# A graph layer on one core: ternary scale moved behind the attention pairs, routing inside projection steps, x loaded first, and last rows transposed in float32

### What is the reference?

```python
xn = layernorm(x)
# graph attention: z = xn W; scores el[src] + er[dst], softmax per dst over the edges, sum of alpha * z[src]
# linear attention: q, k = elu(.) + 1; (q (k^T v)) / (q sum(k)); then @ w_o
x = x + gnn(xn, W, a_l, a_r, src, dst) + mix(xn, w_qkv, w_o)
y = layernorm(x)
w_scale = mean(abs(weight))
q_weight = sign(weight) * (abs(weight) > 0.5 * w_scale)
i_scale = max(abs(y)) / 127.0                      # over all of y
q_input = clip(round(y / i_scale), -128.0, 127.0)
x = x + (q_input @ q_weight.T) * w_scale * i_scale + bias
```

### What was edited?

Edges are loaded by ACT's queue and x goes first on SP's. The square root takes the variance from the aggregate, with epsilon as its bias; the start's DVE work is put in another order (`bucket_codes`, `members`, `root(1)` ahead of `split_lo(0)`). Routes are spread differently over the projection steps, one of them inside a step. The sum of the weights' absolute values and the scale made from it move from ahead of the count's one-hots to the first q pair; one more tile's dot products go ahead of the last one-hots. The count's copies wait bank by bank. The diagonal matrices are gone: the row of scores is broadcast as the stationary operand against `ident`. At the end ACT writes normalised rows, PE transposes them in float32 ahead of the quantisation (tiles 0 and 1 before the maximum is known, tiles 2 to 4 behind it), ACT copies tiles 0 to 2 to `norm_t`, DVE quantises the transposed form, ACT takes the rounding constant off on its way into `quant_t`, and `quant_transposes` is gone. The three runs of `keep_clock` go from 30, 14 and 12 products to 24, 6 and none.

```diff
+        KEPT = 3
...
 
             CUTS = [(0, P // 16 * 16), (P // 16 * 16, P)]
 
-            for lo, hi in CUTS:
-                sp.dma_start(edge_i[lo:hi, :, :], edges.rearrange("a (p t) -> p a t", p=P)[lo:hi, :, :])\
-                  .then_inc(edges_in, 16)
...
 
             def root(t):
 
-                act.wait_ge(ln_s, 5 * t + 5)
-                act.activation(ln[:, t, 1:2], ln[:, t, 0:1], ACT.Sqrt).then_inc(ln_std, 1)
+                act.wait_ge(ln_s, 5 * t + 3)
+                act.activation(ln[:, t, 1:2], mv[:, 1:2], ACT.Sqrt, bias=eps[:]).then_inc(ln_std, 1)
...
+            for lo, hi in ((0, P // 16 * 16), (P // 16 * 16, P)):
+                act.dma_start(edge_i[lo:hi, :, :], edges.rearrange("a (p t) -> p a t", p=P)[lo:hi, :, :])\
+                   .then_inc(edges_in, 16)
             root(0)
             row(0)
             first_hi(0)
             split_rows(0)
             first_hi(1)
             row(1)
+            first_hi(2)
             root(2)
-            first_hi(2)
             split_rows(1)
             first_hi(3)
             row(2)
...
-            act.wait_ge(count_done, 8)
             for nt in range(NT):
+                act.wait_ge(count_done, nt + 1)
                 act.activation(counts[:, nt, :2 * SPART], ps[:P, nt, :2 * SPART], ACT.Copy).then_inc(count_out, 1)
             for b in range(3):
                 n = min(2, NT - 2 * b)
+                act.wait_ge(count_done, NT + b + 1)
...
-            def second_ln(t):
-
-                act.wait_ge(ln_b, LNB * t + 2)
-                act.activation(ln[:, t, 1:2], ln[:, t, 0:1], ACT.Sqrt).then_inc(ln_std, 1)
-                act.wait_ge(ln_b, LNB * t + 5)
-                act.activation(centred[:, t, :], x_sb[:, t, :], ACT.Identity, bias=ln[:, t, 7:8]).then_inc(centred_in, 1)
+            def second_root(t):
+
...
+            def second_rows(t):
+
+                act.wait_ge(ln_b, LNB * t + LNB)
+                for h in range(2):
+                    half = slice(h * CH, (h + 1) * CH)
+                    act.activation(normed[:, t, half], x_sb[:, t, half], ACT.Identity, bias=ln[:, t, 9:10],
+                                   scale=ln[:, t, 6:7]).then_inc(normed_in, 1)
+
+            def copy_norm(t, b):
+                act.wait_ge(norm_ps, 2 * t + b + 1)
+                act.activation(norm_part(t, b), norm_bank(t, b), ACT.Copy).then_inc(norm_out, 1)
 
             for t in range(NT):
                 if t > 0:
...
-                    second_ln(t - 1)
-            second_ln(NT - 1)
-
...
+                    second_root(t - 1)
+                    second_rows(t - 1)
+            copy_norm(0, 0)
+            second_root(NT - 1)
+            copy_norm(0, 1)
+            for b in range(2):
+                copy_norm(1, b)
+            second_rows(NT - 1)
+            for b in range(2):
+                copy_norm(2, b)
+
+            for t in range(NT):
                 for b in range(2):
-                    copy_quant_t(t, b)
+                    act.wait_ge(quant, 2 * t + b + 1)
+                    if t >= 2:
+                        act.wait_ge(ffn_done, 2 * (t - 1))
+                    act.activation(quant_t[:, t % 2, 4 * b:4 * b + 4, :P], level[:, t % 2, 4 * b:4 * b + 4, :],
+                                   ACT.Copy, bias=-MAGIC).then_inc(quant_ready, 1)
 
...
+
+            def bucket_codes():
+
                 dve.wait_ge(edge, 4)
                 dve.tensor_scalar(edge_t[:, 4, :], edge_t[:, 2, :], -1.0, 8.0, ALU.mult, ALU.add).then_inc(edge, 1)
                 dve.scalar_tensor_tensor(edge_t[:, 5, :], edge_t[:, 2, :], 2.0, edge_t[:, 3, :],
                                          ALU.mult, ALU.add).then_inc(edge, 1)
+
+            def members():
...
             buckets()
             statistics(0)
+            bucket_codes()
             root(0)
             statistics(1)
+            root(1)
             split_lo(0)
-            root(1)
             statistics(2)
             root(2)
             split_lo(1)
             statistics(3)
             root(3)
+            members()
             split_lo(2)
             statistics(4)
...
-            def diagonals(j):
...
             def scale_of():
                 dve.wait_ge(fs_ps, 1)
-                dve.tensor_scalar(scales[:, 0:1], ps[:, 7, 0:1], 1.0 / (D * D), None, ALU.mult).then_inc(fscale, 1)
...
-            dve.wait_ge(f_abs, NU)
-            dve.reduce_sum(abs_sum[:, NU:NU + 1], abs_sum[:, :NU], axis=AX.X).then_inc(fscale, 1)
-            for i in range(7):
-                count_onehots(i)
-            scale_of()
-            for i in range(7, OHSLOTS):
+            for i in range(OHSLOTS):
+                if i == FABS:
+                    dve.wait_ge(f_abs, NU)
                 count_onehots(i)
             z_low(0, 0)
-            for nt in range(1, 3):
+            for nt in range(1, NT - 1):
                 z_dots(0, nt)
                 z_low(0, nt)
             for i in range(OHSLOTS, NOH):
                 count_onehots(i)
-            for nt in range(3, NT):
-                z_dots(0, nt)
-                z_low(0, nt)
-            diagonals(0)
+            z_dots(0, NT - 1)
+            z_low(0, NT - 1)
...
+            dve.wait_ge(f_abs, NU)
+            dve.reduce_sum(abs_sum[:, NU:NU + 1], abs_sum[:, :NU], axis=AX.X).then_inc(fscale, 1)
...
+                if r == 0:
+                    scale_of()
...
+                dve.tensor_scalar(c[:, 9:10], c[:, 7:8], c[:, 6:7], None, ALU.mult).then_inc(ln_b, 1)
...
-            dve.tensor_scalar(ln[:, :, 5], ln[:, :, 6], scales[:P, 4:5], 127.0, ALU.mult, ALU.mult).then_inc(gm, 1)
+            dve.tensor_scalar(scales[:, 7:8], scales[:, 4:5], 127.0, None, ALU.mult).then_inc(gm, 1)
...
-                for step, h in [(0, 0), (1, 0), (0, 1), (1, 1)] if t == 0 else [(0, 0), (0, 1), (1, 0), (1, 1)]:
-                    half = slice(h * CH, (h + 1) * CH)
+                for step, b in [(0, 0), (1, 0), (0, 1), (1, 1)] if t == 0 else [(0, 0), (0, 1), (1, 0), (1, 1)]:
+                    part = level[:, t % 2, 4 * b:4 * b + 4, :]
                     if step == 0:
...
+                        if t < KEPT:
+                            dve.wait_ge(norm_out, 2 * t + b + 1)
+                        else:
+                            dve.wait_ge(norm_ps, 2 * t + b + 1)
+                        dve.tensor_scalar(part, norm_part(t, b), scales[:, 7:8], 127.0,
+                                          ALU.mult, ALU.min).then_inc(held, 1)
                     else:
-                        dve.wait_ge(held, 2 * t + h + 1)
-                        dve.tensor_scalar(rows[:, t % 2, half], rows[:, t % 2, half],
-                                          -128.0, MAGIC, ALU.max, ALU.add).then_inc(quant, 1)
+                        dve.wait_ge(held, 2 * t + b + 1)
+                        dve.tensor_scalar(part, part, -128.0, MAGIC, ALU.max, ALU.add).then_inc(quant, 1)
...
             dve.wait_ge(gm, 5)
             for t in range(NT):
                 if t + 2 < NT:
-                    dve.wait_ge(rounded, 1 + 2 * (t + 1))
+                    dve.wait_ge(quant_ready, 2 * (t + 1))
                     quantise(t + 2)
                 finish(t)
...
             pe.wait_ge(zeros_in, 1)
-            keep_clock(30, 7)
...
+                    if nt == 1 and amid is not None:
+                        route(amid)
...
             for k in range(QUAD, KT):
                 step(0, k, k + 1, k % QUAD, lo_count(k))
-                for i in ((), (), (0, 1), (2,))[k - QUAD]:
+                for i in ((), (), (0, 1), (2, 3, 4))[k - QUAD]:
...
-                step(1, k, KT + k + 1, k % QUAD, lo_count(KT + k))
-                for i in ((3, 4), (5, 6, 7), (8, 9), (), (), (), (), ())[k]:
+                step(1, k, KT + k + 1, k % QUAD, lo_count(KT + k), 9 if k == 2 else None)
+                for i in ((5, 6), (7, 8))[k] if k < 2 else ():
                     route(i)
                 if k == 1:
                     pe.wait_ge(cols_ready, 1)
-                elif k == KT - 2:
-                    pe.wait_ge(fscale, 1)
-                    pe.wait_ge(slots, 1)
-                    pe.matmul(ps[:, 7, 0:1], ones[:], abs_sum[:, NU:NU + 1], start=True, stop=True).then_inc(fs_ps, 1)
                 if k > 0:
                     unit_at += load_units(k - 1)
...
             for b in (5, 6, 7, 0, 1, 2, 3, 4):
                 if b == 7:
-                    pe.wait_ge(fscale, 2)
...
+                        pe.wait_ge(el, j * (NT * ELS) + (NT * ELS + 1))
                         for a in range(2):
-                            pe.wait_ge(diag_ready, j * 2 + (a + 1))
                             if a == 0:
                                 pe.wait_ge(kv_free, j * 8 + 1)
                             else:
                                 pe.wait_ge(agg_free, j * UPS + 1)
-                                pe.wait_ge(fscale, 2)
                             for s in range(NT):
```

(98 more changed lines are left out.)

13 lines of the change are left out of this document (4 added, 9 removed).

### Where does the old version spend its time?

How to read it: one execution, slowest core, us unless ns; L and a number is a source line. 1 busy time by engine, 2 the same in 40 slices (tenths; PEclk the granted TensorE clock), 3 DMA queues, 4 the chain that set the end, 5 groups by cost and what they waited for, 6 DMA issues and landing times.

```text
span 422.4 us, 7493 instructions
## 1 busy us (share of the span) xinstructions
PE 409.4 (97%) x2524; PEld 346.4 (82%) x2524; DVE 304.1 (72%) x857; ACT 203.1 (48%) x360; POOL 102.7 (24%) x113
## 2 busy tenths in 40 slices
PE   8699999988999999999999999999999999999996
PEld 4487777787888888888888888999999888888664
DVE  7888974997459698665686884287797397647783
ACT  2666757607656755635567556245434032121371
POOL 4501121200221210111212101468564011222020
PEclk9999999999999999999999999999999999999999
DMA  7883985721673634435736344567655000000034
GB/s 210 225 275 75 297 233 119 150 51 38 127 156 68 132 72 97 99 62 111 159 68 133 70 96 99 125 166 232 213 173 174 17 0 2 1 0 2 0 103 141
DMA packets 26226, 48.27 MB, mean 114 GB/s; under 512 B 3352, under 2 KB 3852, under 8 KB 26198
## 3 DMA queue, kind: packets, MB, share of 16 engines
q1 hardware_dynamic: 19458, 35.72, 28.8%
q0 software_dynamic: 6480, 11.80, 17.6%
q10 hardware_dynamic: 260, 0.38, 0.3%
HBM read 45.33 MB, written 2.56 MB: 113 GB/s over the span
## 4 chain that ended last, share of the span: by engine, by line
PE 84%; DVE 10%; ACT 3%; issue 2%; DMA 0%; POOL 0%; SPq 0%; ACTq 0%; DVEq 0%
PE ps L1249 23%; PE ps L1250 22%; PE ps L1251 22%; PE ps L1563 4%; DVE onehot_s L822 3%; PE ps L1392 3%; PE ps L1446 2%; DVE onehot_d L821 2%; PE ps L1256 1%; PE ps L1429 1%; PE ps L1407 1%; PE ps L1455 1%; PE ps L1275 1%; PE ps L1265 1%; DVE junk L901 1%
## 5 line engine op out<-in xcount | busy, mean ns | idle before, releaser
L1249 PE MATMUL ps<-w_hi,act_hi 128*125 128x512 f32 x240 | 98.4, 410 | 4.5 <-POOL w_lo L376 2.7
L1250 PE MATMUL ps<-w_lo,act_hi 128*125 128x512 f32 x240 | 94.9, 396 | 0.0
L1251 PE MATMUL ps<-w_hi,act_lo 128*125 128x512 f32 x240 | 94.9, 395 | 0.0
L383 POOL DMA_DIRECT2D w_lo<-in_weights x45 | 39.3, 874 | 206.5 <-ACT w_lo L483 206.3
L418 ACT ACTIVATE w_hi<-w_raw 128x512 fp32r<-128x512 f32 x52 | 32.8, 630 | 53.2 <-PE ps L1251 50.1
L1249 PEld LDWEIGHTS ps<-w_hi,act_hi 128*125 128x125 f32 x240 | 44.8, 187 | 15.5 <-DVE act_lo L848 2.9
L1251 PEld LDWEIGHTS ps<-w_hi,act_lo 128*125 128x125 f32 x240 | 44.6, 186 | 11.4
L1250 PEld LDWEIGHTS ps<-w_lo,act_hi 128*125 128x125 f32 x240 | 44.8, 187 | 9.4
L1249 PE MATMUL ps<-act_hi,w_hi 128*128 128x312 f32 (+1 forms) x128 | 39.7, 310 | 0.0
L1250 PE MATMUL ps<-act_lo,w_hi 128*128 128x312 f32 (+1 forms) x128 | 39.1, 306 | 0.0
L1251 PE MATMUL ps<-act_hi,w_lo 128*128 128x312 f32 (+1 forms) x128 | 39.1, 306 | 0.0
(11 more groups left out here) (208 smaller groups left out, 842.8 us busy)
## 6 DMA issues: line engine op xcount, KB each, us to landing
w_raw<-in_weights SPq DMA_DIRECT2D x80, 256.0 KB, 2.9
w_lo<-in_weights POOLq DMA_DIRECT2D x45, 256.0 KB, 4.3
f_raw<-in_ffn_weights SPq DMA_DIRECT2D x20, 256.0 KB, 3.4
f_more<-in_ffn_weights SPq DMA_DIRECT2D x12, 256.0 KB, 5.6
x_sb<-in_x SPq DMA_DIRECT2D x5, 448.0 KB
out<-x_sb SPq DMA_DIRECT2D x9, 224.0 KB
alr_first<-in_a_lr SPq DMA_DIRECT2D x1, 448.0 KB
bias_sb<-in_bias SPq DMA_DIRECT2D x1, 448.0 KB
```

Source lines behind the costliest of these rows:

```text
L383: pool.dma_start(w_lo[:, n % QUAD, :], weights[n], accum_op=ALU.add).then_inc(lo_in[n % QUAD], 16)
L1249: pe.matmul(dst, a[0], b[0], start=first, stop=False)
L1250: pe.matmul(dst, a[0], b[1], start=False, stop=False)
L1251: return pe.matmul(dst, a[1], b[0], start=False, stop=last)
```

### How long did it take before?

| what | value |
|---|---|
| median of 3 runs | 424.62 us (424.14 to 425.61) |
| the profiled execution's own time | 424.14 us |
| span of the profile | 422.4 us |
| PE busy | 409.4 us (97%) |
| DVE busy | 304.1 us (72%) |
| ACT busy | 203.1 us (48%) |
| share of the chain that ended last | PE 84%, DVE 10%, ACT 3% |

### Faster or slower?

New time over old: 0.9859, so faster.

The changed kernel takes 418.92 us (median of 4 runs, 417.94 to 420.05) against 424.49 us (424.14 to 425.61) for the kernel before on the same chip: a ratio of 0.9859 with a 95% interval of 0.9818 to 0.99. In a later series it took 418.50 us, ratio 0.9863 (0.9833 to 0.9893). The forecast was 417.2 us, within 414.0 to 420.5.

What follows compares the result with a forecast made beforehand. Three stretches were taken as not held by PE's own work: start, counting and end. Gains of 2, about 2.7 and 2.67 us sum to about 7.4 us, giving 417.2 us, range 414.0 to 420.5 us.

Steps and rivals of the forecast that it cites:

- 2 us at the start: Start: earlier statistics, second tile's rows and third weight unit give 2 of 2.92 us of ACT and PE idle time.
- 2.7 at the counting: Between projections and attention: DVE's 4.14 us wait goes; PE was short by 2.89 us, so about 2.7 come back.
- 2.67 at the end: Around the feed-forward products: 0.31 + 0.60 + 4 x 0.44 us of transposes and copy leave the path.
- The change starts the statistics earlier: Start: DVE turns to x only at 5.97 us; starting sooner is part of the 2 us gain.
- The rival of the prediction, a falling clock: Start or around the maximum: PE at 1.2 GHz with fewer keep-clock products; if lasting, about 426.5 us; chance of slower 0.04.

Runs made afterwards that it cites:

- The start alone: Kernel before with edges on ACT's queue, roots from the aggregate, DVE's new start order, third weight unit sooner, 24 zeros: 423.91 us, ratio 0.9974.
- a later variant of the start: Changed kernel with early scale, edge operations behind the third root, fourth weight unit split sooner, 27 zeros plus 5: 417.79 us; with one ternary unit moved, 417.58 us.

### Why was the prediction right, and which of its terms were not?

The prediction was 417.2 us, from 2 us at the start, 2.7 at the counting and 2.67 at the end, 7.4 us in all. The kernel took 418.92 us, 5.6 us less than before, inside the range of 414.0 to 420.5 us.

**The main cause of the gain is that DVE no longer waits for the weights' absolute sums ahead of the counting one-hots.** That wait was 4.14 us at 70.65 us of the kernel before. With it gone PE is busy 29.70 us instead of 27.11 us from 90 to 120 us, and the first copy of the counts comes 4.00 us sooner, 3.7 of them beyond what the start had gained. With the wait alone put back into the changed kernel the time was 425.09 us, no better than the kernel before (423.81 us in that series). The forecast of 2.7 us counted only PE's missing time from 90 to 120 us. Of that 2.6 us came back, 2.2 in PE's waits for one-hots and 0.4 in its wait for the copies of the counts (0.70 us before, 0.29 after), which now go bank by bank; the other 1.1 us of the 3.7 these rows don't divide. Putting the wait back cost more than 4 us because PE's clock fell with it, to a mean of 0.94 of full speed from 90 to 120 us and again from 310 to 340 us; the one execution whose clock hardly fell took 421.50 us.

**The second cause is the end, and its term was nearly right.** The forecast of 2.67 us was the first transpose and copy (0.31 + 0.60 us) and four times 0.44 us of transposes between the feed-forward products. In the trace the stretch ahead of the first feed-forward product is 0.81 us shorter and the products themselves, 17.38 us without a break instead of 19.52 us, 2.14 us: 2.95 us. The transposes between the products left the path as forecast. The first 0.81 us came another way than forecast: ACT's copy is still made, and what PE does between the maximum and the first feed-forward product is now 2.85 us of transposes of later tiles, in place of zeros, a transpose and the wait for the copy. The end alone in the kernel before gave 421.17 us against 424.65, 3.5 us; the routes, the counting and the scale alone gave 421.84 us, 2.8 us after what they give back later. Both are uncertain by over 1 us, so the times don't tell which of the two is the larger.

**The start was mis-sized: 2 us were forecast, 0.3 came.** "The change starts the statistics earlier" is the sentence that failed. The edge operations stay ahead of the statistics in DVE's order, and on ACT's queue, beside x on SP's, the edge list lands later: its transfer is 4.31 us in the chain of waits, where it was 1.75 us. So the statistics began at 6.19 us instead of 5.97. The start alone gave 423.91 us against 424.65, ratio 0.9974 (0.9942 to 1.0006). The rival of the prediction, a falling clock, was there but did not last: with 24 zeros instead of 30, PE idled 2.27 us ahead of the first transposes and 1.33 us behind them, and then worked at 1.2 GHz, with 0.63 us for a product instead of 0.40. It is not new, though: the kernel before, with its 30 zeros, has such a spell in its profiled execution as well, and its clock from 12 to 60 us is 0.96 where the changed kernel has 0.93. With 30 zeros in the changed kernel it was 1.00 and the time 417.40 us, 6.4 us less than the kernel before in that series; the 0.7 us more are within the noise. In two executions whose clock stayed at full speed the product for the routing totals starts at 30.98 us with the old start and at 31.05 us with the new one and 30 zeros: at that point the new order is worth nothing by itself.

**What the prediction didn't have: about 2.8 us of the lead are given back between the counts and the output product** in the profiled execution (4.00 us ahead at the counts, 1.21 at the linear attention's numerator, right ahead of the output product), 1.35 us in another. The prediction named no cost for the place to which the scale of the ternary weights moved, the first q pair; there it put 0.43 us of work on DVE. Behind it a comparison that takes 0.48 us met POOL's subtractions and took 1.29 and 1.52 us; with the operations behind it, one of them shorter for that, this made DVE another 0.92 us late. The ternary weights were done later, so SP, which works in order, issued the next loads later, and DVE's waits for ACT's exponentials rose from 2.9 to 6.3 us. With the scale made ahead of the pairs the comparison took 0.49 us again, and 0.7 us of the lead were given back; in four more kernels with the early scale it was 0.1 us or less, in the profiles of four other kernels with the scale in the pair 1.2 to 2.7 us. So these runs show that the place of the scale causes the loss; the way from DVE over SP to ACT is read from the chain of waits. In time that kernel took 417.88 us, 5.9 us less than the kernel before in its series, a gain over 5.6 us whose size the medians don't resolve. Why the loss is 2.8 us in one execution and 1.35 in another stays open.

So of the 7.4 us forecast the start took 1.7 and the pairs 2.8 away, and the counting and the end added 1.0 and 0.3: 0.3 + 3.7 - 2.8 + 2.95 = 4.2 us between the profiled spans. The medians differ by 5.6 us, since the profiled execution of the changed kernel was the slowest of its four and that of the kernel before the fastest. The forecast held in part by luck: its two largest terms were low, and that made up for some of a start that brought next to nothing and a loss that it didn't have. With both undone, the spell at the start and the loss in the pairs, by 30 zeros and the scale ahead of the pairs, the kernel took 416.57 us, ratio 0.984 (0.9805 to 0.9876), against 424.19 us.

### What carries over to other kernels?

An operation that is moved "off the path" is to be looked at where it lands: on an engine that works in order it shifts everything behind it, and here 0.43 us on DVE changed which POOL operations it met and which loads came late. An earlier load helps only if what stands ahead of its consumer in the engine's order is early too. When products that keep the clock are taken away, compare the granted clock of the stretch behind them, not only the time that they took, and in more than one execution: here the same start kept its clock in one and lost it in another.

### What did the runs show of the hardware that was not expected?

- A short DVE operation that starts while POOL works on SBUF may be held until POOL is done. A comparison of 128x512 took 1.29 and 1.52 us instead of 0.48 and ended 0.28 and 0.29 us behind the end of POOL's subtraction; an edge operation of 125x80 took 2.05 us instead of 0.20 and ended 0.06 us behind two pieces of POOL's work in a row, subtractions until 16.72 us and the filling of a tile until 17.62 us. The Trainium skill, page "GPSIMD Engine Reference", section "1. Specifications", says that the two engines share their SBUF interfaces and contend where the DVE instruction is in a 2-port mode or has two inputs from SBUF. The traces agree for an operation with two inputs, `tern`, which took 1.66 us beside POOL's subtraction and 0.75 us without; whether the held operations with one input were in such a mode no trace shows. One operation lost 0.8 to 1.85 us.
- PE's clock fell to 1.2 GHz after two gaps of 2.27 and 1.33 us, and also after 0.89 and 1.35 us, with only transposes between them; with the first gap filled and a gap of 1.34 us left it stayed at 2.4 GHz. But gaps of the same length don't always do the same: the old start fell to products of 0.63 us behind gaps of 1.52 and 0.47 us in one execution and stayed at 0.39 us behind 1.37 and 0.47 us in another; a later variant of the start fell behind 1.82 us in one execution and stayed behind 1.83 us in another.
- The same kernel runs with different clocks: the kernel before took 422.69 to 423.55 us in one series where the granted clock was 0.999 to 1.0, and 423.81 to 424.89 us where it was 0.991. A difference of 1 us between two kernels can be that alone.
